# Layer 3 of a three-layer graph network: when the tile step runs, and how a group that meets two tiles is multiplied

### What does this kernel compute?

```python
# layers 1 and 2: the GCN layer of x, applied twice, each followed by relu
norm = dinv[src] * dinv[dst]
agg = segment_sum(h[src] * norm[:, None], dst) + h * (2.0 * dinv * dinv)[:, None]   # h = x @ W
x = layernorm(x + relu(gcn(relu(gcn(x, W1, b1)), W2, b2)))
# layer 3
agg = segment_sum((x @ W_l.T + b_l)[src], dst)
x = layernorm(x + agg / maximum(deg, 1.0)[:, None] + x @ W_r.T)
```

### Which lines change?

In layer 3 the tile step of ScalarE and VectorE lags by three groups, and no longer two; TensorE's still lags by two. For each group, two new numbers are worked out ahead of layer 1 from the tiles of its two halves (chunks 0 and 1, chunks 2 and 3): whether the border lies in the first half, and whether the order of the halves is another than sorted edges have, in which case the general path is taken. A doubled group in layer 3 multiplies the half that the border cuts twice and the other half once. If the border is in the first half, the order is: split half for the old tile, whole and split halves for the new tile. Otherwise it is: whole and split halves for the old tile, whole half for the new tile. In all groups of layer 3 but those of the first kind the whole chunks go ahead of the split ones, behind a wait for the gathered rows in place of the waits for the split parts, which now stand ahead of the split chunks. The copy of the destinations at the start moves from VectorE to ScalarE, and the numbers of the groups pass through DRAM as four rows of floats in place of two rows of integers. The core of the diff follows; VectorE's lag is changed as ScalarE's is, and `whole_m` and `final_m` are the counts of the gathers that complete a group's rows.

```diff
--- before
+++ after
@@ -14,7 +14,8 @@
 STAGE = 8
 NEXTS = 2
 COUNT = 32
-LAG = 2
+LAG = (2, 2, 3)
+RING = 4
 PE_LAG = 2
 SUMS = 2
 PAIRED = 2
...
@@ -623,11 +635,18 @@
                 hots(0, COLS // COUNT - 1)
 
             dve.wait_ge(group_rows_loaded, 16)
-            link(dve.tensor_reduce(group_range[0:GROWS, 0, :], dst_g[0:GROWS], AX.X, ALU.min))
-            link(dve.tensor_reduce(group_range[0:GROWS, 1, :], dst_g[0:GROWS], AX.X, ALU.max))
-            dve.tensor_scalar(range_i[0:GROWS], group_range[0:GROWS], 7, None, ALU.arith_shift_right)\
+            dst_halves = dst_g[0:GROWS].rearrange("p a (h e) -> p (a h) e", h=2)
+            link(dve.tensor_reduce(half_range[:, 0, :], dst_halves, AX.X, ALU.min))
+            link(dve.tensor_reduce(half_range[:, 1, :], dst_halves, AX.X, ALU.max))
+            link(dve.tensor_scalar(half_tile_i, half_range, 7, None, ALU.arith_shift_right))
+            link(dve.tensor_copy(half_tile.rearrange("p m a h -> p m (a h)"), half_tile_i))
+            link(dve.tensor_reduce(group_notes[:, 0, :], half_tile[:, 0], AX.X, ALU.min))
+            link(dve.tensor_reduce(group_notes[:, 1, :], half_tile[:, 1], AX.X, ALU.max))
+            lowest = group_notes[:, 0, :]
+            link(dve.tensor_tensor(group_notes[:, 2, :], half_tile[:, 1, :, 0], lowest, ALU.is_gt))
+            link(dve.tensor_tensor(begins_over[:, :, 0], half_tile[:, 0, :, 1], lowest, ALU.is_gt))
+            dve.tensor_tensor(group_notes[:, 3, :], group_notes[:, 2, :], begins_over[:, :, 0], ALU.subtract)\
                .then_inc(raw_made, 1)
-            dve.tensor_copy(dst_rel[:, :], dst_c)
 
             dve.wait_ge(counted, 1)
             dve.tensor_scalar(degree[:, :], count_ps, SELF_LOOP_W, None, ALU.add).then_inc(degree_made, 1)
...
@@ -545,13 +557,13 @@
                                     act.activation(part_hi[:, s % SPLIT, :], rows[:, s, 0:PAIRED * D],
                                                    ACT.Copy).then_inc(hi_made, 1)
 
-                            done = act.snap(before[s % LAG], min_val=0, max_val=LAST)
+                            done = act.snap(before[(s - LAG[layer]) % RING], min_val=0, max_val=LAST)
                             first = act.snap(seen, min_val=0, max_val=LAST)
                             with act.If(done > first):
                                 with act.Fori(first, done) as t:
                                     step(as_tile(act, t))
                                 act.reg_mov(seen, done)
-                            act.reg_mov(before[s % LAG], hi_of(act, i * SLOTS + s, r))
+                            act.reg_mov(before[s % RING], hi_of(act, i * SLOTS + s, r))
                 first = act.snap(seen, min_val=0, max_val=LAST)
                 with act.If(first < LAST):
                     with act.Fori(first, LAST) as t:
...
@@ -962,11 +985,13 @@
                     for c in chunks:
                         hot = hot_of(paired, whole, h, c)
                         if c < PAIRED:
-                            pe.matmul(to, hot, part_hi[:, q, c * D:(c + 1) * D], start=opens and c == 0, stop=False)
-                            last = pe.matmul(to, hot, part_lo[:, q, c * D:(c + 1) * D], start=False, stop=False)
+                            pe.matmul(to, hot, part_hi[:, q, c * D:(c + 1) * D], start=opens and c == chunks[0], stop=False)
+                            last = pe.matmul(to, hot, part_lo[:, q, c * D:(c + 1) * D], start=False,
+                                             stop=closes and c == chunks[-1])
                         else:
                             from_rows = final if c == CHUNKS - 1 else rows[:, s, c * D:(c + 1) * D]
-                            last = pe.matmul(to, hot, from_rows, start=False, stop=closes and c == CHUNKS - 1)
+                            last = pe.matmul(to, hot, from_rows, start=opens and c == chunks[0],
+                                             stop=closes and c == chunks[-1])
                     return last
 
                 if layer < 2:
...
@@ -1008,24 +1035,54 @@
                                 stand_alone(pe)
                                 pe.wait_ge(final_gathered, finals)
                                 stand_alone(pe)
-                            pe.wait_ge(hi_made, n + (s + 1))
-                            pe.wait_ge(lo_made, pieces_done + ((s + 1) * PAIRED + HI_BANKS))
-                            add_chunks(lo, s, onehot, whole_hot, s % SPLIT, range(CHUNKS - 1))
-                            with pe.If(hi > lo):
-                                last = add_chunks(lo, s, onehot, whole_hot, s % SPLIT, range(CHUNKS - 1, CHUNKS),
-                                                  closes=layer == 2)
-                                if layer == 2:
-                                    last.then_inc(agg_done[layer], 1)
-                                else:
-                                    close(lo)
+
+                            def split_made():
+                                pe.wait_ge(hi_made, n + (s + 1))
+                                pe.wait_ge(lo_made, pieces_done + ((s + 1) * PAIRED + HI_BANKS))
+
+                            if layer < 2:
+                                split_made()
+                            else:
+                                pe.wait_ge(gathered[s], whole_m if s < SLOTS - 1 else final_m)
+                            def add_old(chunks, **marks):
+                                return add_chunks(lo, s, onehot, whole_hot, s % SPLIT, chunks, **marks)
+
+                            def add_new(chunks):
+
                                 pe.wait_ge(agg_taken[layer], lo + 1)
                                 v = pe.snap(pe.snap(met_two) + 1)
                                 pe.reg_mov(met_two, v)
                                 pe.wait_ge(onehot_next_made, v)
-                                last = add_chunks(hi, s, onehot_next, whole_hot_next, s % NEXTS, range(CHUNKS), opens=True)
+                                last = add_chunks(hi, s, onehot_next, whole_hot_next, s % NEXTS, chunks, opens=True)
                                 last.then_inc(split_free, 1)
-                            with pe.Else():
-                                add_chunks(lo, s, onehot, whole_hot, s % SPLIT, range(CHUNKS - 1, CHUNKS)).then_inc(split_free, 1)
+
+                            if layer < 2:
+                                add_old(range(CHUNKS - 1))
+                                with pe.If(hi > lo):
+                                    add_old(range(CHUNKS - 1, CHUNKS))
+                                    close(lo)
+                                    add_new(range(CHUNKS))
+                                with pe.Else():
+                                    add_old(range(CHUNKS - 1, CHUNKS)).then_inc(split_free, 1)
+                            else:
+                                split = list(range(PAIRED))
+                                whole = list(range(PAIRED, CHUNKS))
+                                with pe.If(hi > lo):
+                                    crosses = pe.value_load(ranges[0:1, bass.ds(3 * GROUPS + i * SLOTS + s, 1)], min_val=0,
+                                                            max_val=1)
+                                    with pe.If(crosses > 0):
+                                        split_made()
+                                        add_old(split, closes=True).then_inc(agg_done[layer], 1)
+                                        add_new(whole + split)
+                                    with pe.Else():
+                                        add_old(whole)
+                                        split_made()
+                                        add_old(split, closes=True).then_inc(agg_done[layer], 1)
+                                        add_new(whole)
+                                with pe.Else():
+                                    add_old(whole)
+                                    split_made()
+                                    add_old(split).then_inc(split_free, 1)
                             pe.reg_mov(cur, hi)
 
                             done = pe.snap(before[s % PE_LAG], min_val=0, max_val=LAST)
```

More of the change, by code:

```diff
@@ L46, in gnn_program @@
     LAST = TILES - 1
-    NUMBERS = 3 * GROUPS + 1
+    NUMBERS = 4 * GROUPS + 1
     FIRST = SPLIT * PAIRED * D * 2 + (SPLIT + NEXTS) * CHUNKS * P
@@ L53, in gnn_program @@
     table = [nc.dram_tensor(f"table{n}", (ROWS, D), fp32, kind="Internal").ap() for n in range(3)]
-    raw_dram = nc.dram_tensor("raw_ranges", (2, GROUPS), i32, kind="Internal").ap()
+    raw_dram = nc.dram_tensor("raw_ranges", (4, GROUPS), fp32, kind="Internal").ap()
     range_dram = nc.dram_tensor("ranges_dram", (1, NUMBERS), i32, kind="Internal").ap()
@@ L133, in gnn_program, with small @@
         assert at[0] <= FIRST
-        raw_i = notes[:, 0:2 * GROUPS].bitcast(i32)
-        raw_f = notes[:, 2 * GROUPS:4 * GROUPS]
+        raw_f = notes[:, 0:4 * GROUPS]
         assert NUMBERS <= 2 * D
```

(46 more changed lines are left out.)

### Where does the old version spend its time?

The page is one execution under the profiler, slowest core; times in us unless marked ns, Lnnn a source line. Parts: engine busy times, 40 slices in busy tenths (PEclk is TensorE's granted clock), DMA queues, the critical chain, the costliest instruction groups (busy, mean ns, idle before and its releaser), DMA issues.

```text
span 3344.2 us, 83518 instructions
## 1 busy us (share of the span) xinstructions
PE 3090.4 (92%) x9628; PEld 1661.7 (50%) x9629; DVE 1780.0 (53%) x5065; ACT 1635.2 (49%) x2464; POOL 2339.9 (70%) x2469
## 2 busy tenths in 40 slices
PE   8399999999999969999999999978999999999999
PEld 7244444444444434454445445534555555555554
DVE  8644444444444435555555555544555555555554
ACT  0045554555555534555555555544555555555554
POOL 0277777777777757777777777757777777777772
PEclk9999999999999989999999999999999999999999
DMA  4777777787878767888888888867787777777773
GB/s 164 271 233 239 239 240 239 239 240 237 241 234 244 236 184 237 254 258 255 250 254 252 254 254 253 254 200 222 233 239 240 235 239 231 237 232 233 234 228 118
DMA packets 284595, 783.90 MB, mean 234 GB/s; under 512 B 62377, under 2 KB 62546, under 8 KB 283752
## 3 DMA queue, kind: packets, MB, share of 16 engines
q0 software_dynamic: 196560, 644.25, 64.5%
q10 hardware_dynamic: 55824, 102.78, 8.9%
q1 hardware_dynamic: 31368, 29.86, 2.9%
HBM read 725.30 MB, written 51.38 MB: 232 GB/s over the span
## 4 chain that ended last, share of the span: by engine, by line
PE 44%; POOL 31%; issue 15%; DMA 3%; DVE 2%; ACTq 1%; ACT 1%; DVEq 1%; POOLq 1%; PEldq 0%
POOL rows L391 30%; PE agg_ps L969 18%; PE prod_ps L904 7%; PE agg_ps L965 5%; PE agg_ps L966 5%; PE prod_ps L912 5%; DMA rows<-table,src_body 3%; PE turn_ps L872 2%; PE turn_ps L924 1%; PE agg_ps L936 1%; ACT part_hi L545 1%; PE turn_ps L928 1%; DMA table<-rows 1%; POOL tail L391 0%; ACTq L238 0%
## 5 line engine op out<-in xcount | busy, mean ns | idle before, releaser
L391 POOL DMA_INDIRECT rows<-table,src_body x2418 | 2295.9, 950 | 936.3 <-issue 903.4
L542 ACT ACTIVATE hi_ps<-rows 128x512 fp32r<-128x512 f32 x1248 | 708.4, 593 | 1218.1 <-DMA rows<-table,src_body 853.4
L969 PE MATMUL agg_ps<-rows,whole_hot 128*128 128x512 f32 x2340 | 1122.9, 600 | 0.0
L805 DVE TENSOR_TENSOR part_lo<-rows,hi_ps 128x512 fp32r<-128x512 f32 x1248 | 799.8, 680 | 583.1 <-ACT hi_ps L542 581.4
L965 PE MATMUL agg_ps<-part_hi,onehot 128*128 128x512 f32 x1248 | 647.7, 519 | 180.6 <-ACT part_hi L545 154.1
L545 ACT ACTIVATE part_hi<-rows 128x1024 fp32r<-128x1024 f32 x624 | 649.6, 1041 | 0.0
L799 DVE TENSOR_SCALAR onehot<-window,dst_rel 128x128 fp32r<-128x128 bf16 x1248 | 322.5, 309 | 589.0 <-issue 483.9
L969 PEld LDWEIGHTS agg_ps<-rows,whole_hot 128*128 128x128 f32 x2340 | 447.2, 191 | 323.9 <-issue 268.9
L966 PE MATMUL agg_ps<-part_lo,onehot 128*128 128x512 f32 x1248 | 494.0, 396 | 0.0
L965 PEld LDWEIGHTS agg_ps<-part_hi,onehot 128*128 128x128 f32 x1248 | 236.5, 190 | 426.6 <-issue 398.4
L799 DVE TENSOR_SCALAR whole_hot<-window,dst_rel 128x128 f32<-128x128 bf16 x1248 | 315.8, 304 | 0.0
(11 more groups left out here) (126 smaller groups left out, 1898.0 us busy)
## 6 DMA issues: line engine op xcount, KB each, us to landing
tail<-table SPq DMA_DIRECT2D x4992, 2.0 KB
rows<-table,src_body POOLq DMA_INDIRECT x2418
mine<-table ACTq DMA_DIRECT2D x98, 256.0 KB
table<-z ACTq DMA_DIRECT2D x98, 256.0 KB
pair<-x_rows ACTq DMA_DIRECT2D x49, 256.0 KB
pair<-table ACTq DMA_DIRECT2D x49, 256.0 KB
y_rows<-z ACTq DMA_DIRECT2D x49, 256.0 KB
rows<-x_rows SPq DMA_DIRECT2D x3, 2048.0 KB, 19.5
```

The costliest lines, as they stand in the source:

```text
L391: pool.indirect_dma_start(place, None, table[layer], bass.IndirectOffsetOnAxis(ap=src_body[:, b, s, c:c + 1], axis=0))\
L542: act.activation(hi_ps[:, (s * PAIRED + c) % HI_BANKS, :], rows[:, s, c * D:(c + 1) * D], ACT.Copy).then_inc(hi_ps_made, 1)
L805: dve.tensor_tensor(part_lo[:, s % SPLIT, c * D:(c + 1) * D], rows[:, s, c * D:(c + 1) * D], hi_ps[:, (s * PAIRED + c) % HI_BANKS, :], ALU ...
L969: last = pe.matmul(to, hot, from_rows, start=False, stop=closes and c == CHUNKS - 1)
```

### What were the times without the change?

| | |
|---|---|
| median of 3 executions | 3344.7 us (3344.6 to 3350.82) |
| the profiled execution, its own time | 3345.99 us |
| its span | 3344.2 us |
| TensorE matmuls busy | 3090.4 us (92%) |
| GpSimd busy | 2339.9 us (70%) |
| VectorE busy | 1780.0 us (53%) |
| ScalarE busy | 1635.2 us (49%) |
| DMA moved | 783.90 MB, mean 234 GB/s |
| chain that ended last | PE 44%, POOL 31%, issue 15%, DMA 3% |

### What was predicted before the run?

The prediction took TensorE as layer 3's limit, with GpSimd's gather pace as the floor once 63 us of products went: last gather at 3274 us plus 33 us behind it gives 3307; it predicted 3306 us, range 3286 to 3324.

### Did it help?

The kernel needs nearly the same time, 0.41% more.

The changed kernel took 3357.74 us (median of 6 executions, 3356.99 to 3362.63) against 3344.68 us (6 executions) for the kernel before: a ratio of 1.0041, with an interval of 1.0030 to 1.0052. It is slower by 13 us, although the products that the change takes out are gone: the page counts 9436 matmuls where there were 9628, which is 192 fewer, or 48 doubled groups of four instructions.

The account below looks back on a forecast made before the run.

Parts of the forecast that it names:

- 63 us of TensorE work, all on today's path: Layer 3: one half-group taken out of each of 48 doubled groups, 48 x 1.32 = 63 us; alone 3282 us.
- pace of the gathers: GpSimd, both layers: one gather per 1.25 us taken as a floor, so the last moves only from 3289 to 3274 us.
- the tail behind them: End of the kernel, after the last gather: 55 us before the change, perhaps 33 us with TensorE kept up.
- The strongest way to slower: Layer 3's tile steps: TensorE waits for ScalarE's step, 2 us in 49 tiles, 98 us against 63 saved, 3380 us.

### Why was the prediction wrong?

The main cause of the measured outcome: between the tile steps of layer 3 the pace of TensorE is set by the control instructions of its own sequencer (loads of numbers into registers, register operations and branches, which the profile's busy times leave out), and the change adds 1.05 us of them to each doubled group, a group that meets two tiles (3.78 to 4.83 us: a load of one more number, 0.78 us, and one more branch, 0.27 us). Two runs that change control alone show that control sets the pace. With the changed kernel's loads done for eight groups at once, and every product, wait and gather as it was, the time fell from 3357.7 to 3312.9 us, on two chips where the kernel before took 3344.7 us; with one unused load per group added to the kernel before, it rose from 3344.7 to 3455.5 us. No run took out the change's own load and branch alone; what they cost is read from the sequencer's rows.

Point by point:

- "63 us of TensorE work, all on today's path" is the step that failed: the prediction took TensorE for the limit of layer 3 and let the products taken out shorten the time. The work did go: 192 fewer matmul instructions, 23 groups without their first whole half and 25 without their second split half. But a TensorE that is 99.8% busy was taken for one whose products alone set the pace. The products of a plain group (one tile) take 2.65 us and the control for the next one 3.28 us, and between tile steps the sequencer hardly paused in the kernel before either (7 us in all in 151 groups). The products of a doubled group (5.30 us) and of the tile step were the reserve that covered the difference. The change took the doubled group's reserve (now 3.58 or 4.37 us of products, against 4.83 us of control).
- Where the 63 us went: TensorE's idle time rose from 2.5 to 51 us (2300 to 3280 us). The missing products shortened only the sequencer's pauses in the tile step, and the added control took that up. Between the first and the last hand-over of a group's products in layer 3 (207 intervals from group to group) the 48 doubled groups took 48 us more, the 48 groups with a tile step 43 us less, and the other 111 groups 4 us more: 9 us more in all. The pauses left in the changed kernel are still 218 us of 1071 us (268 of 1063 us before), but the sequencer cannot spend them on later groups: in a tile step its hand-over stops with 17 products ahead of the array. The rest of the 13 us, about 5 us in the two profiled executions, stood ahead of layer 3 (whose first gather started at 2251.1 against 2246.3 us); with eight groups' loads at once, and the same layers 1 and 2, that gather started at 2246.1 us, so these 5 us are not shown to belong to the change.
- The forecast pace of the gathers and the tail behind them (the last gather at 3274 us and 33 us behind it, 3307 us) were right in mechanism, but the changed kernel never came that far. The floor of 1.25 us for a gather held where control was shortened (eight groups' loads at once): the last gather started at 3272.7 us, with 38.6 us behind it. In the changed kernel TensorE stayed the slower one, the last gather started at 3301.3 us, and the 56 us behind it stayed as they were.
- The strongest way to slower that the prediction named, a wait in the tile step for ScalarE's later step, did not occur: TensorE waited 1.7 us for the copied sums in 980 us, once. The changed kernel with its lag alone put back to two took 3353.9 us, where the kernel before took 3346.1 us: at most a few us less. The wait is real where TensorE keeps up with the gathers: with eight groups' loads at once it was 20.0 us in 17 waits.
- Rivals that fell, on a chip where the kernel before took 3346.1 us: with the order of the chunks alone it took 3350.6 us with 4.4 us of gaps that no wait explains (33.4 us in the changed kernel), and with only the branch moved ahead of a group's products 3348.6 us with 0.5 us of them. The changed kernel with one whole chunk of every group put ahead of the branches took 3351.1 us, with 20 us more products than the change has: more products did not make it slower.

The Trainium skill, "Perfetto Trace Analysis" (Sequencer Loop), says that the sequencer pushes engine instructions into a queue and starts control instructions itself. The trace agrees: in the changed kernel products ran beside control from 2504.49 to 2507.06 us, and then the array stood for 1.86 us, until control had handed over the next one.

### What carries over to other kernels?

A matmul engine near 100% busy need not be set by its products alone: in a kernel with registers, branches and loads per step, add up the sequencer's own instructions per step and compare them with the step's products before taking products away. Where they are about equal, each step of saved products has to pay for the branch and the load that find it. Loading the numbers of several steps at once turned this change from 13 us slower into 32 us faster.

### What did the runs show of the hardware?

- A load of one number into a TensorE register took 0.30 us (median in layer 3 of the kernel before; 6 of 398 took 0.8 us and more). An added load with its bounds check and sum lengthened a group's control by 0.85 us. A load of eight numbers at once took 0.59 us.
- A compare-and-branch on TensorE's sequencer took 171 ns in the mean in layer 3 of the kernel before (most of them 67 to 210 ns). The Trainium skill, "Advanced Engine Details and Errata" (Control Flow Timing), gives about 108 ns; the measurement decides.
- The sequencer stood still with 17 products ahead of the array: in 47 of the 48 tile steps of layer 3 of the kernel before, its hand-over stopped three times, each time with 17 products handed over and not started (in one of them until 2700.30, 2702.01 and 2703.73 us). A plain group has eight products, so 17 are about two plain groups, all that one tile step can buy for the groups behind it; in the changed kernel 32 of the 48 issue gaps from 2300 to 3280 us stand ahead of the third or fourth group behind a step.
